# Two attention heads side by side in TensorE's columns, and one weighting for both

## The chip, the cores and the metric

The kernel runs on one core of a Trainium2 chip. Its engines are TensorE (PE; its weight loads are PEld), VectorE (DVE), ScalarE (ACT), GpSimd (POOL) and SyncE (SP), which here only issues transfers. The metric is the device time of one execution in microseconds.

## The reference, cut to what matters

A stack of four layers of graph attention or convolution and expert networks is computed on 3125 nodes with 256 features. The change is in the first attention of layer 2's graph part, with four heads of 64 channels, and it touches the attention in layer 0's expert part (four heads of 4 channels) through code that both share.

```
h = (x @ W).reshape(n, H, C)                    # H = 4, C = 64
e = leaky_relu(es[src] + ed[dst], 0.2)
p = exp(e - segment_max(e, dst)[dst])
z = segment_sum(p, dst)
out = segment_sum(h[src] * (p / z[dst])[:, :, None], dst)
```

## The kernel before

The kernel treats attention as dense. A table holds, for every pair of a source node and a destination node, how many edges join them; 25 tiles of 128 nodes make the padded 3200. In a tile of scores the 128 partitions are sources and up to 512 columns are destinations, so the segment sum is a matmul: `h` of one source tile as weights, the weighted exponentials streaming through.

The function is `attend_heads`, called by `gat`, for layer 2 with the tag l2g_a (`ch + 1` = 65 wide: 64 channels of a head and a column of ones, whose sum is the total `z`) and for layer 0 with the tag l0f_gat (5 wide, `slim`). A **span** is a pair of heads (`per` = 2) and up to four destination tiles. l2g_a has 14 spans, 7 for each pair of heads; the last of each seven is 128 columns wide, the others 512. A span has 25 **batches**, one for each source tile, of two **units**, one for each head. (In layer 0 there are 8 spans of 16 batches.)

What each engine does in turn of its own instruction stream, which sets the order:

- TensorE, step b: for both heads the scores of batch b in a bank of `z` (L1430; 6 rows at partitions 0 and 32; five banks, so unit u waits for the exponential of unit u - 5), then the second part of batch b - 1's scores (L1439; 9 rows at partitions 64 and 96, after ScalarE's ReLU), then the sums of batch b - `lag` (L1450, lag 4). A float32 matmul shows as two passes, each with its weight load, so the sums of a batch are four passes. After the sums of t = 3 and t = 6 it turns the old span's sums back (`turn_back`, L1415), head 0 and then head 1, both through the one bank `misc`; the second waits until VectorE has read the first. Four batches ahead of a new span it turns the "tops" for it (`turn_tops`, L1406).
- ScalarE, step b: ReLU of both units of b in place (L1487), at the turn of a span the flattening of head 0 (a copy of its sums to SBUF, L1475), the exponential of unit 0 of b - 1 (L1498) into a ring `p` of 12 tiles, the flattening of head 1, the exponential of unit 1.
- VectorE, unit by unit: the weighting p = min(p, 1) * counts (L1547); at units 16 to 18 of a span the three parts of the old span's finish for head 0 (add, reciprocal, product: L1528, L1531, L1535), at units 22 to 24 those for head 1; and, spread evenly, the looks (L1516): a maximum over 3200 columns that a later span's tops need, two for each destination tile, so up to 8 in a span.
- SyncE fetches counts and masks ahead, ten and two deep. GpSimd builds the tops of the next span.

In l2g_a both heads' sums are [65, n] in banks of their own (`acc[0:65, h]`). In layer 0's stage head h stands at partitions 32h to 32h + 5 of its bank.

## Time and profile before

| | |
|---|---|
| time, three runs | 5535.16, 5538.3, 5543.15 us; median 5538.3 |
| profiled execution | 5540.65 us, its span 5538.5 us |
| mean granted TensorE clock | 0.892 |
| TensorE busy | 4345.2 us (78% of the span) |
| VectorE busy | 3239.0 us (58%) |
| ScalarE busy | 2114.2 us (38%) |
| l2g_a, sums and scores | 3051 to 3860 us, 809 us |
| layer 0's stage of the same function | 1355 to 1650 us, 295 us |

The page follows the time of the program's slowest core, here the only one. Busy shares are means over stages with very different limits, so they are read by stretch. Lengths of matmuls overlap; how fast they follow each other is read from their starts.

### The profile page before, as it was taken

To read this page: it belongs to the slowest core of one execution; us is meant where nothing else is said; L and a number is where in the kernel's file an instruction comes from. 1 tells how busy PE (TensorE), PEld (TensorE's weight loads), DVE (VectorE), ACT (ScalarE), POOL (GpSimd) and SP (SyncE) were. 2 spreads that over 40 slices of the span, in tenths; PEclk is the share of its full clock that TensorE was granted. 3 is DMA by queue.
4 is the path that set the end of the run, shared out by engine and by line. 5 is a ranking of instruction groups with operands and counts; after the bars stand their busy time and mean duration, and the time that the engine had idled before them with its cause. 6 is when DMAs were issued, how large, how long until landed. Compare 5 with 4: busy or idle time off the path is not lost. (4 is left out here: it accounts for less than half of the span.)

```text
span 5538.5 us, 59101 instructions
## 1 busy us (share of the span) xinstructions
PE 4345.2 (78%) x18690; PEld 2859.3 (52%) x18690; DVE 3239.0 (58%) x6093; ACT 2114.2 (38%) x4158; POOL 1233.8 (22%) x1488
## 2 busy tenths in 40 slices
PE   1447559976874989799997998999697596989677
PEld 1335447763114767677774223223576464757466
DVE  7867461126977479621115998995797245453533
ACT  0003232125881055422223887888455111021322
POOL 1577777700300010000000112110011210000055
PEclk9968789996877999889998998999899698999889
DMA  8205441144535655400002443443453334644077
GB/s 347 121 1 177 138 146 49 39 142 161 167 107 180 211 187 190 115 1 0 0 0 87 152 160 126 160 160 95 158 192 113 122 111 138 200 145 152 24 211 216
DMA packets 453232, 720.19 MB, mean 130 GB/s; under 512 B 113846, under 2 KB 255538, under 8 KB 446940
## 3 DMA queue, kind: packets, MB, share of 16 engines
q1 hardware_dynamic: 402124, 674.29, 36.6%
q0 software_dynamic: 31152, 22.08, 1.6%
q10 hardware_dynamic: 19680, 20.48, 1.2%
q8 instruction: 132, 2.16, 0.2%
q14 instruction: 144, 1.18, 0.1%
HBM read 587.11 MB, written 134.25 MB: 130 GB/s over the span
## 5 line engine op out<-in xcount | busy, mean ns | idle before, releaser
L1450 PE MATMUL l2g_a_agg_acc<-all_x,l2g_a_h 128*65 128x512 f32 (+1 forms) x1400 | 644.6, 585 | 23.8 <-ACT l2g_a_agg_flat L1475 21.1
L428 POOL DMA_INDIRECT table<-first_count,first_cell x416 | 451.6, 1085 | 283.8 <-DVE first_cell L376 148.8
L1547 DVE SCALAR_TENSOR_TENSOR all_x<-all_x,l2g_a_agg_counts 128x512 f32<-128x512 f32 (+1 forms) x700 | 405.0, 627 | 121.5 <-ACT all_x L1498 121.2
L1487 ACT ACTIVATE l2g_a_agg_z<-l2g_a_agg_z 128x512 f32<-128x512 f32 (+1 forms) x700 | 344.3, 538 | 141.2 <-PE l2g_a_agg_z L1430 115.9
L2030 DVE SCALAR_TENSOR_TENSOR all_x<-l1f_moe_py,l1f_gate,all_x 128x256 f32 x200 | 96.7, 484 | 439.8 <-PE l1f_moe_py L1987 439.8
L1498 ACT ACTIVATE all_x<-l2g_a_agg_z 128x512 f32<-128x512 f32 (+1 forms) x700 | 353.7, 569 | 0.1
L883 PE MATMUL l3g_agg_acc<-l3g_agg_halves,l3g_agg_exact 128*128 128x512 f32 x1250 | 304.2, 398 | 51.7 <-DVE l3g_agg_exact L936 46.7
L1450 PEld LDWEIGHTS l2g_a_agg_acc<-all_x,l2g_a_h 128*65 128x65 f32 x1400 | 169.6, 144 | 284.9 <-issue 205.2
L2014 ACT ACTIVATE l1f_moe_hid<-l1f_moe_ph,l1f_vec 128x640 f32<-128x640 f32 x160 | 141.3, 883 | 417.2 <-PE l1f_moe_ph L2001 417.2
L1681 PE MATMUL l1g_gat_agg_acc<-l1g_gat_h,l1g_gat_agg_p 128*128 128x257 f32 x1250 | 282.3, 386 | 21.1 <-DVE l1g_gat_agg_p L1768 14.2
L1681 PE MATMUL l2g_b_agg_acc<-l2g_b_h,l2g_b_agg_p 128*128 128x257 f32 x1250 | 283.4, 387 | 19.6 <-DVE l2g_b_agg_p L1768 12.8
L883 PEld LDWEIGHTS l3g_agg_acc<-l3g_agg_halves,l3g_agg_exact 128*128 128x128 f32 x1250 | 237.4, 191 | 114.2 <-DVE l3g_agg_exact L936 47.9
L428 POOL DMA_INDIRECT table<-all_count,all_cell x256 | 255.4, 998 | 86.8 <-issue 83.7
L1681 PEld LDWEIGHTS l2g_b_agg_acc<-l2g_b_h,l2g_b_agg_p 128*128 128x128 f32 x1250 | 237.9, 193 | 62.6 <-DVE l2g_b_agg_p L1768 20.1
L1681 PEld LDWEIGHTS l1g_gat_agg_acc<-l1g_gat_h,l1g_gat_agg_p 128*128 128x128 f32 x1250 | 236.7, 192 | 63.9 <-DVE l1g_gat_agg_p L1768 21.9
L2110 DVE TENSOR_TENSOR l0f_moe_part<-l0f_moe_py,l0fw_b 128x256 f32<-128x256 f32 x100 | 42.5, 425 | 305.8 <-PE l0f_moe_py L2087 305.8
L936 DVE TENSOR_SCALAR l3g_agg_exact<-l3g_agg_counts 128x640 fp32r<-128x640 f32 x250 | 123.3, 493 | 147.4 <-PE l3g_agg_acc L883 141.7
L1043 PE MATMUL l0g_agg_acc<-l0g_agg_halves,l0g_agg_exact 128*128 128x512 f32 x575 | 141.5, 402 | 70.6 <-DVE first_z L1081 70.5
L1016 ACT ACTIVATE l0g_agg_mask<-l0g_agg_pt,first_unit 128x512 bf16<-128x512 f32 (+3 forms) x175 | 101.6, 637 | 242.4 <-PE l0g_agg_pt L1065 236.0
L1547 DVE SCALAR_TENSOR_TENSOR l0f_gat_agg_p<-l0f_gat_agg_p,l0f_gat_agg_counts 128x512 f32<-128x512 f32 x256 | 163.1, 685 | 43.7 <-ACT l0f_gat_agg_p L1498 43.7
L2001 PE MATMUL l1f_moe_ph<-l1f_xt,l1f_w 128*128 x640 | 184.3, 442 | 0.0
L1987 PE MATMUL l1f_moe_py<-l1f_w,l1f_moe_hid 128*128 128x256 f32 x800 | 179.7, 380 | 5.3 <-ACT l1f_moe_hid L2014 5.3
(804 smaller groups left out, 9110.2 us busy)
## 6 DMA issues: line engine op xcount, KB each, us to landing
l3g_agg_counts<-table SPq DMA_DIRECT2D x250, 320.0 KB, 3.5
l2g_a_agg_counts<-table SPq DMA_DIRECT2D x300, 256.0 KB, 4.4
table<-counting_eye_rows SPq DMA_DIRECT2D x25, 1600.0 KB, 37.3
l0g_agg_counts<-table SPq DMA_DIRECT2D x125, 320.0 KB
l1g_agg_counts<-table SPq DMA_DIRECT2D x125, 320.0 KB, 3.4
l2g_a_mask<-far SPq DMA_DIRECT2D x50, 800.0 KB, 4.4
l1g_gat_agg_counts<-table SPq DMA_DIRECT2D x150, 256.0 KB, 3.8
l2g_b_agg_counts<-table SPq DMA_DIRECT2D x150, 256.0 KB, 4.0
```

What stands on the lines that cost most here:

```text
L428: pool.indirect_dma_start(self.table, bass.IndirectOffsetOnAxis(ap=self.cell[:, b, p:p + 1], axis=0), self.count(b, p), None, bounds_check ...
L883: last = pe.matmul(acc[:, to % n_banks, :], exact[:, i % n_exact, j * P:(j + 1) * P], halves[:, k, :], start=(k == 0), stop=False, skip_gr ...
L936: dve.tensor_scalar(exact[:, i % n_exact, :], counts[:, i % n_ring, :], WHOLE, None, ALU.min).then_inc(counts_set, 1)
L1043: last = pe.matmul(acc[:, j, :], exact[:, i % n_exact, j * P:(j + 1) * P], halves[:, k, :], start=(kk == 0), stop=end, skip_group_check=True)
L1450: pe.matmul(to, rhs(t, r * per + h), p[:, u % n_p, 0:n], start=(t == 0), stop=(t == nt - 1), skip_group_check=True).then_inc(summed, 1)
L1487: act.activation(z[:, u % nz, 0:n], z[:, u % nz, 0:n], ACT.Relu, scale=1.0 - SLOPE).then_inc(bent, 1)
L1498: act.activation(p[:, u % n_p, 0:n], z[:, u % nz, 0:n], ACT.Exp).then_inc(exp_ready, 1)
L1547: dve.scalar_tensor_tensor(out=w, in0=w, scalar=1.0, in1=counts[:, b % n_counts, 0:n], op0=ALU.min, op1=ALU.mult).then_inc(weighted, 1)
L1681: last = pe.matmul(acc[:, j, 0:width], p[:, u % n_p, j * P:(j + 1) * P], rhs(t, 0), start=(t == 0), stop=(t == nt - 1), skip_group_check=True)
L1987: last = pe.matmul(py[:, ny % 4, 0:D], hid[-1][:, e % nh[-1], k, tt * P:(tt + 1) * P], last_w[:, e, k, :], start=(k == 0), stop=(k == k_la ...
L2001: last = pe.matmul(ph[:, nb % 2, j, 0:half], w[:, e, k, m * P:(m + 1) * P], rhs, start=(k == 0), stop=(k == kk - 1))
L2014: act.activation(hid[kind][:, e % nh[kind], m, :].rearrange("p (j n) -> p j n", j=2), ph[:, nb % 2, :, 0:half], func, bias=bias[:, e, m:m ...
```

## The change

For l2g_a (`whole`, which is `not slim`): the sums of head 0 and head 1 are matmuls of 64 weight columns into partitions 0 to 63 and 64 to 127 of one bank. The totals are matmuls with the column of ones alone, collected over two batches: four of them, at partitions 0, 32, 64 and 96 of a second bank, after the odd batches (and two after the 25th). They read `p` again, so ScalarE also waits for `totalled` before it reuses a tile of the ring. Both banks are flattened at full height once both heads' sums and the totals are done, and TensorE starts a new span's sums only after both. Turning back goes by halves of two destination tiles: for each tile a transpose of the sums and a product of the totals with `picks`, a [128, 2] tile of zeros and ones, which adds the even and the odd batches' totals. The finish of a half makes two products, one a head. GpSimd prepares `picks` ahead of its first tops, TensorE clears the second bank once.

For both callers: VectorE waits for both heads' exponentials and weights them in one instruction over [128, 2, n], the counts read twice.

```diff
@@ attend_heads
-        flat = s.sb("flat", [64 if slim else width, 1 if slim else per, 512])
+        flat = s.sb("flat", [64 if slim else P, 1 if slim else 2, 512])
+        picks = None if slim else s.sb("picks", [P, per])
@@ gpsimd
+                else:
+                    pool.memset(picks[:], 0.0).then_inc(cols_set, 1)
+                pool.wait_ge(cols_set, 3)
                 pool.memset(cols[:, :, 0:2, 0:3], 1.0).then_inc(cols_set, 1)
+                for k in range(0 if slim else 2 * per):
+                    pool.wait_ge(cols_set, 4 + k)
+                    pool.memset(picks[32 * k:32 * k + 1, k % per:k % per + 1], 1.0).then_inc(cols_set, 1)
@@ tensor
+                        for i, j in enumerate(tiles_of(sp, k)):
+                            pe.transpose(misc[:, i * P:(i + 1) * P], flat[:, 0, j * P:(j + 1) * P], c.ident[:])
+                            last = pe.matmul(misc[:, 2 * P + i * per:2 * P + (i + 1) * per], flat[:, 1, j * P:(j + 1) * P], picks[:],
+                                             start=True, stop=True, skip_group_check=True)
...
+                def add_up(b):
+                    sp, t, r, t0, n = batch(b)
+                    for h in range(per):
+                        u = b * per + h
+                        pe.wait_ge(weighted, u + 1)
+                        if t == 0 and sp:
+                            pe.wait_ge(flat_ready, sp * per)
+                        pe.matmul(acc[f * h:f * (h + 1), 0, 0:n], rhs(t, r * per + h)[:, 0:f], p[:, u % n_p, 0:n], start=(t == 0),
+                                  stop=(t == nt - 1), skip_group_check=True).then_inc(summed, 1)
+                    if t % 2 == 0 and t < nt - 1:
+                        return
+                    for back in range(t % 2, -1, -1):
+                        for h in range(per):
+                            at, u = 32 * (per * ((t - back) % 2) + h), (b - back) * per + h
+                            last = pe.matmul(acc[at:at + 1, 1, 0:n], rhs(t - back, r * per + h)[:, f:f + 1], p[:, u % n_p, 0:n],
+                                             start=(t - back < 2), stop=(t - back >= nt - 2), skip_group_check=True)
+                    last.then_inc(totalled, 1)
@@ scalar
+                        act.wait_ge(summed, (sp + 1) * nb * per)
+                        act.wait_ge(totalled, (sp + 1) * -(-nb // 2))
...
+                                if whole:
+                                    act.wait_ge(totalled, totals_at((u - n_p) // per))
@@ vector
-                        for h in range(nh):
-                            last = dve.tensor_tensor(out(t0, m, r * per + k + h), sums[:, h, :, 0:f],
+                        for h in range(per):
+                            last = dve.tensor_tensor(out(first, m, r * per + h), sums[:, h, :, 0:f],
                                                      over_last(total[:, h, 0:m], f), ALU.mult)
...
-                    dve.wait_ge(exp_ready, u + 1)
                     if u % per == 0:
+                        dve.wait_ge(exp_ready, u + per)
                         dve.wait_ge(counts_in[b % n_counts], 16 * (b // n_counts + 1))
-                    w = p[:, u % n_p, 0:n]
-                    dve.scalar_tensor_tensor(out=w, in0=w, scalar=1.0, in1=counts[:, b % n_counts, 0:n], op0=ALU.min,
-                                             op1=ALU.mult).then_inc(weighted, 1)
+                        w = p[:, u % n_p:u % n_p + per, 0:n]
+                        dve.scalar_tensor_tensor(out=w, in0=w, scalar=1.0, in1=over_mid(counts[:, b % n_counts, 0:n], per),
+                                                 op0=ALU.min, op1=ALU.mult).then_inc(weighted, per)
```

## Rows read from the trace of the kernel before

**Rows 1.** The page, its list of the costliest groups of instructions.
```profile
L1450 PE MATMUL l2g_a_agg_acc<-all_x,l2g_a_h 128*65 128x512 f32 (+1 forms) x1400 | 644.6, 585 | 23.8 <-ACT l2g_a_agg_flat L1475 21.1
```

**Rows 2.** Busy time by stretch: PE, PEld, DVE, ACT, POOL; granted clock, DMA.
```profile
3051.00:3860.00 809.00, 751.08 (x2930) 222.60 (x2927) 701.32 (x951) 666.98 (x1428) 125.38 (x195) 0.94 0.42 141
3111.00:3174.80 63.80, 59.34 (x213) 15.91 (x212) 58.83 (x73) 52.88 (x104) 8.78 (x15) 0.95 0.45 155
```

**Rows 3.** Timeline, steady state: start us, length us, engine, line, what.
```profile
3301.96 0.39 PE L1430 MATMUL l2g_a_agg_z<-l2g_a_agg_top_rows,l2g_a_src_rows 6*128 6x512 bf16 x2
...
3301.97 0.39 PE L1439 MATMUL l2g_a_agg_z<-l2g_a_agg_top_rows,l2g_a_src_rows 9*128 9x512 bf16 x2
...
3302.29 1.93 PE L1450 MATMUL l2g_a_agg_acc<-all_x,l2g_a_h 128*65 128x512 f32 x4
3302.39 1.07 ACT L1487 ACTIVATE l2g_a_agg_z<-l2g_a_agg_z 128x512 f32<-128x512 f32 x2 [1.06 <-PE l2g_a_agg_z L1430]
...
3302.77 0.14 PEld L1450 LDWEIGHTS l2g_a_agg_acc<-all_x,l2g_a_h 128*65 128x65 f32 x1 [0.29 <-DVE all_x L1547]
3303.20 0.14 PEld L1450 LDWEIGHTS l2g_a_agg_acc<-all_x,l2g_a_h 128*65 128x65 f32 x1 [0.29 <-issue]
3303.36 1.09 ACT L1498 ACTIVATE all_x<-l2g_a_agg_z 128x512 f32<-128x512 f32 x2
...
3304.15 0.39 PE L1430 MATMUL l2g_a_agg_z<-l2g_a_agg_top_rows,l2g_a_src_rows 6*128 6x512 bf16 x2
```

**Rows 4.** Timeline, the turns of two spans.
```profile
3104.64 4.29 DVE L1547 SCALAR_TENSOR_TENSOR all_x<-all_x,l2g_a_agg_counts 128x512 f32<-128x512 f32 x7
...
3108.66 0.39 PE L1430 MATMUL l2g_a_agg_z<-l2g_a_agg_top_rows,l2g_a_src_rows 6*128 6x512 bf16 x2
...
3110.79 3.58 PE L1450 MATMUL l2g_a_agg_acc<-all_x,l2g_a_h 128*65 128x512 f32 x4 [1.73 <-ACT l2g_a_agg_flat L1475]
3111.01 0.60 ACT L1475 ACTIVATE l2g_a_agg_flat<-l2g_a_agg_acc 65x512 f32<-65x512 f32 x1
...
3116.33 1.29 DVE L1547 SCALAR_TENSOR_TENSOR all_x<-all_x,l2g_a_agg_counts 128x512 f32<-128x512 f32 x2 [1.58 <-ACT all_x L1498]
...
3172.45 0.39 PE L1430 MATMUL l2g_a_agg_z<-l2g_a_agg_top_rows,l2g_a_src_rows 6*128 6x512 bf16 x2
```

**Rows 5.** Timeline, the finish of half a span and what follows.
```profile
3124.56 3.48 DVE L1516 CUSTOM_DVE_ANT_0 l2g_a_junk<-l2g_a_es_own,l2g_a_mask 128x3200 bf16<-128x3200 f32 x1
...
3127.97 0.69 DVE L1547 SCALAR_TENSOR_TENSOR all_x<-all_x,l2g_a_agg_counts 128x512 f32<-128x512 f32 x1
...
3130.48 0.43 PE L1415 MATMUL l2g_a_agg_misc<-all_ident,l2g_a_agg_flat 65*128 65x65 f32 x4 [2.73 <-DVE l2g_agg L1535]
...
3130.84 0.39 PE L1430 MATMUL l2g_a_agg_z<-l2g_a_agg_top_rows,l2g_a_src_rows 6*128 6x512 bf16 x2
...
3132.88 1.29 DVE L1547 SCALAR_TENSOR_TENSOR all_x<-all_x,l2g_a_agg_counts 128x512 f32<-128x512 f32 x2 [1.95 <-ACT all_x L1498]
...
3134.64 0.43 PE L1430 MATMUL l2g_a_agg_z<-l2g_a_agg_top_rows,l2g_a_src_rows 6*128 6x512 bf16 x2
```

**Rows 6.** Timeline, GpSimd at the start of the stage.
```profile
3035.97 0.12 POOL L1370 MEMSET l2g_a_agg_cols<- 128x24 f32 x1
```

**Rows 7.** Timeline, the narrow form of the loop in layer 0.
```profile
1500.99 1.03 PE L1450 MATMUL l0f_gat_agg_acc<-l0f_gat_agg_p,l0f_gat_h 128*5 128x512 f32 x4
1501.90 1.17 ACT L1498 ACTIVATE l0f_gat_agg_p<-l0f_gat_agg_z 128x512 f32<-128x512 f32 x2
...
1502.64 0.39 PE L1430 MATMUL l0f_gat_agg_z<-l0f_gat_agg_top_rows,l0f_gat_src_rows 6*128 6x512 bf16 x1 [0.30 <-ACT l0f_gat_agg_p L1498]
```

**Rows 8.** Groups by shape, VectorE in layer 2's second attention: x count, busy us, mean ns.
```profile
L1768 DVE SCALAR_TENSOR_TENSOR l2g_b_agg_p<-l2g_b_agg_p,l2g_b_agg_counts 128x1024 f32<-128x1024 f32 x60 | 73.1, 1219 | 0.0
...
L1768 DVE SCALAR_TENSOR_TENSOR l2g_b_agg_p<-l2g_b_agg_p,l2g_b_agg_counts 128x512 f32<-128x512 f32 x30 | 20.5, 684 | 0.0
```

**Rows 9.** Busy time by stretch, one span of layer 0's stage.
```profile
1468.00:1506.90 38.90, 32.35 (x137) 5.32 (x136) 37.92 (x54) 33.54 (x69) 10.83 (x17) 0.82 0.49 164
```

More of the change, by code:

```diff
@@ L1316, in attend_heads @@
     f = width - 1
-    w_back = 64 if slim else width
+    whole = not slim
+    halves = 2
     def batch(b):
@@ L1323, in batch, with totals_at, tiles_of @@
         return sp, t, r, t0, m * P
+    def totals_at(b):
+        sp, t = divmod(b, nb)
+        return sp * -(-nb // 2) + t // 2 + 1
+    def tiles_of(sp, k):
+        m = spans[sp][2]
+        return range(2 * k, 2 * k + 2) if 2 * k + 2 <= m else range(m - 1, m)
     with Scope(nc, tag) as s:
@@ L1409, in turn_back @@
                 def turn_back(sp, k):
-                    pe.wait_ge(flat_ready, (sp + 1) * per if slim else sp * per + k + 1)
+                    pe.wait_ge(flat_ready, (sp + 1) * per)
                     pe.wait_ge(tops_copied, min(sp + 2, len(spans)))
@@ L1413, in turn_back @@
                         pe.wait_ge(back_read, sp * backs + k)
-                    for j in range(spans[sp][2]):
-                        last = pe.transpose(misc[:, j * w_back:(j + 1) * w_back], flat[0:w_back, k, j * P:(j + 1) * P],
-                                            c.ident[0:w_back, 0:w_back])
-                    last.then_inc(back_ready, 1)
+                    if slim:
+                        for j in range(spans[sp][2]):
+                            last = pe.transpose(misc[:, j * 64:(j + 1) * 64], flat[0:64, 0, j * P:(j + 1) * P], c.ident[0:64, 0:64])
+                    else:
+                        for i, j in enumerate(tiles_of(sp, k)):
+                            pe.transpose(misc[:, i * P:(i + 1) * P], flat[:, 0, j * P:(j + 1) * P], c.ident[:])
+                            last = pe.matmul(misc[:, 2 * P + i * per:2 * P + (i + 1) * per], flat[:, 1, j * P:(j + 1) * P], picks[:],
+                                             start=True, stop=True, skip_group_check=True)
+                    last.then_inc(back_ready, 1)
+                def add_up(b):
[16 more added lines that the diff above has]
+                if whole:
+                    pe.matmul(acc[:, 1, :], c.zero[0:1, 0:P], c.zero[0:1, 0:512], start=True, stop=True, skip_group_check=True)
                 turn_tops(0)
@@ L1443, in _ @@
                         sp, t, r, t0, n = batch(b - lag)
-                        for h in range(per):
+                        if whole:
+                            add_up(b - lag)
+                        for h in range(per if slim else 0):
                             u = (b - lag) * per + h
@@ L1470, in flatten @@
                     n = spans[sp][2] * P
[L1471 removed]
+                    if slim:
+                        act.wait_ge(summed, (sp + 1) * nb * per - (per - 1 - h))
+                    else:
+                        act.wait_ge(summed, (sp + 1) * nb * per)
+                        act.wait_ge(totalled, (sp + 1) * -(-nb // 2))
                     if sp:
[L1473 to L1474 removed]
+                        act.wait_ge(back_ready, sp * backs)
+                    rows = slice(32 * h, 32 * h + width) if slim else slice(0, P)
                     act.activation(flat[rows, 0 if slim else h, 0:n], acc[rows, h, 0:n], ACT.Copy).then_inc(flat_ready, 1)
@@ L1520, in finish @@
                     r, t0, m = spans[sp]
-                    nh = per if slim else 1
                     done = 2 * (sp * backs + k)
-                    pitch = 32 if slim else width
-                    sums = misc[:, 0:m * nh * pitch].rearrange("p (j h w) -> p h j w", j=m, w=pitch)
-                    tot = total[:, 0:nh, 0:m]
+                    first = t0
+                    if slim:
+                        sums = misc[:, 0:m * per * 32].rearrange("p (j h w) -> p h j w", j=m, w=32)
+                        totals = sums[:, :, :, f]
+                    else:
+                        first, m = t0 + tiles_of(sp, k)[0], len(tiles_of(sp, k))
+                        sums = misc[:, 0:m * P].rearrange("p (j h w) -> p h j w", j=m, w=f)
+                        totals = misc[:, 2 * P:2 * P + m * per].rearrange("p (j h) -> p h j", h=per)
+                    tot = total[:, :, 0:m]
                     if part == 0:
                         dve.wait_ge(back_ready, sp * backs + k + 1)
-                        dve.tensor_scalar(tot, sums[:, :, :, f], eps, None, ALU.add).then_inc(fin, 1)
+                        dve.tensor_scalar(tot, totals, eps, None, ALU.add).then_inc(fin, 1)
                     elif part == 1:
```

15 lines of the change are left out of this document (6 added, 9 removed).

## The prediction

> **What bounds the kernel now.** I read the page first: its list of groups puts the sums of "l2g_a", layer 2's four-head attention, on top [rows 1]. Then the sums by stretch: that stage takes 809 of 5538.5 us, TensorE busy 751 and VectorE 701 of them, and in one full span of its loop (3111.0 to 3174.8) both stand at 59 of 63.8 us [rows 2]. Neither is the bound alone, so shares can't price the change; the timeline has to.
>
> In the steady state [rows 3] a batch (one source tile, both heads) repeats every 2.19 us on TensorE (scores at 3301.96 and 3304.15). The four score matmuls start together, the sums 0.32 later; their passes start 0.48 and 0.43 apart (weight loads at 3302.77 and 3303.20), and from the third pass to the next scores it is 0.95: 0.43 + 0.52. VectorE's weightings start 0.602 apart ((4.29 - 0.68)/6 [rows 4]), 1.20 a batch, and a search for a maximum (a "look") takes 3.41 us to the next instruction (3124.56 to 3127.97 [rows 5]). A full span with 8 looks and two finishes (about 0.47 each, worked out from the same stretch) needs 25 x 1.20 + 8 x 3.41 + 0.94 = 58.4 us of VectorE; TensorE needs 25 x 2.19 = 54.8.
>
> Such a span is one path in three segments, and they add up to it:
> A, the turn: from the last scores ahead of the flattening (3108.66) through two ReLUs, the flattening of head 0, an exponential, the flattening of head 1, the sums (1.73 us idle ahead of them) and the next scores, to the first weighting these feed (3116.33): 7.67 us. About 1.6 of it is low clock: the four passes take 3.58 us where they take 1.93 at the full one [rows 3, 4].
> B: VectorE weights batches 4 to 9, with two looks between, and finishes half of the old span; TensorE waits 2.73 us for that before it may turn the other half, and new scores come at 3130.84: 14.51 us [rows 4, 5].
> D: 18 batches at TensorE's pace, one of them at low clock (3.79 instead of 2.19, 3130.84 to 3134.64) and one with 0.43 of turning, to the next turn at 3172.45: 41.61 us [rows 4, 5].
> 7.67 + 14.51 + 41.61 = 63.8, the whole span. TensorE's pace sets two thirds of it, VectorE a quarter.
>
> **The change, part by part.** Durations are of the profiled execution (span 5538.5, its own time 5540.65; the median of the three runs is 5538.3, within 0.05%), so differences go straight onto the median.
>
> *Sums side by side.* 64 columns for head 0 beside 64 for head 1 replace two matmuls of 65. No row shows such a pair. The layer 0 stage has its two heads in different groups of 32 columns: its four passes take 1.03 us where the 65-wide ones take 1.93 [rows 3, 7], 0.9 less, two pass lengths saved. I take the same here, sums 0.86 us instead of 1.71 a batch; the other end is no overlap, 1.71.
>
> *Totals apart.* Each head's total becomes a matmul of one column, four of them every second batch in four groups of 32 columns. All four at once cost one matmul, two passes, 0.86 us; two by two, 1.71. Four such streams are in no row; the nearest are the four scores that start together, in four row groups [rows 3], and the pair of rows 7. I take 0.86 and 0 to 0.1 for going over to another division of the array (0.52 against 0.43 ahead of the scores [rows 3]).
>
> The Trainium skill, "TensorE: Matmul & The Clock Gate", section "Measured speedup vs the span model", has three column tiles side by side at 2.38 times one, not 3. The pair in rows 7 loses next to nothing, and no row has three or four. An estimate by that page, a fifth lost on the totals, would make the sum some 30 us longer.
>
> *New pace in D.* In an even batch TensorE has 0.32 + 0.86 + 0.1 = 1.28 us of work, but head 1's scores need a free one of five banks, so the exponential of head 0 of two batches before: from the scores 0.43 to the ReLU, 0.97 to the exponential [rows 3], 0.68 to the scores it frees (1501.90 to 1502.64 is 0.74, with exponentials that are 0.08 a pair longer [rows 3, 7]): 2.07 us. The odd batch, with the totals: 0.32 + 4 x 0.43 + 0.1 to 0.2 = 2.14 to 2.24. Two batches: 4.21 to 4.31, against 4.38. The overlap gives 0.85 a batch; totals and banks take nearly all of it back. Nine pairs gain 0.6 to 1.5 us, the 25th batch's own totals cost 0.15, the low-clock batch (four slow passes either way) stays: D -0.9, from -0.4 to -1.4.
>
> *A.* Both flattenings must now end before the first sum, and VectorE waits for both exponentials. Scores to the second flattening 2.35 [rows 4], its length 0.60, 0.15 to the sums, these to the scores 0.96 (1.8 at low clock), then 0.43 + 0.97 + 0.48 + 0.61 to the end of the second exponential: 6.6 us, or 7.4 at low clock, against 6.1 and 7.67. TensorE idles 2.8 us there instead of 1.73, so I expect low clock: A -0.1, ends +0.5 and -1.
>
> *One weighting for two heads.* 128x1024 takes 1219 ns where 128x512 takes 684 [rows 8]: 0.535 more, so 1.13 instead of 1.20 a batch, 0.07 saved. It counts where VectorE sets the pace. In B four batches save 0.27. But the finish's last part then stands behind both heads of batch 9, and is two instructions: from the look's end to the turning 1.13 + 0.29 + 1.13 + 0.48 + 0.15 = 3.2 us against 2.51 (3127.97 to 3130.48 [rows 5]). B +0.4. In layer 0's stage VectorE is busy 37.9 of 38.9 us of a span of 16 batches [rows 9]; there 1.1 a span is on the path, less 0.3 for waiting on the second exponential: six spans with looks, -5, and nothing in the two without.
>
> *Rest.* GpSimd clears one more tile and writes four ones in a chain ahead of the first tops: five times about 0.24 (a write takes 0.12 [rows 6], and I allow as much for each chained wait), +1.2. The last totals and two more small products: +0.8. TensorE's clearing of a bank lies under GpSimd's work (else 0.3); ScalarE's new waits are met, as the ring of 12 is freed five batches on while TensorE's order holds the exponentials to four. The two short spans gain about 1 together. In the two spans with few looks the later finish costs what D gives.
>
> Sum: ten spans at -0.1 + 0.4 - 0.9 = -0.6 make -6, layer 0 -5, short spans -1, ends +2: -10. Small stalls that I don't see are likelier than small gains, so I say -8: **5530 us**, no change: a difference under 0.2% (11 us) can't be told from none on this kernel.
>
> **Rivals.**
> R1, slower: the sums keep TensorE at work 2.6 of 4.3 us, before 3.4 of 4.4, and the clock does as in layer 0's stage: granted 0.82 there, 0.95 here [rows 2, 9]. A batch more at low clock costs 1.6 us (3.79 - 2.19 [rows 5]); two more in each of 12 spans +38, of which VectorE hides some: 5568. It decides from one a span on. For it: the longer idle time in A; against: in D the idle pieces are 0.7 us. Chance 0.14.
> R2, slower: the columns don't overlap. Heads one after the other: even batch 2.14, odd 3.05, 5.2 for two against 4.38, D +7; in B TensorE then needs 7 x 2.6 = 18 us against 14.9, +3.5; 12 spans, +100 to +130: 5650. Totals two by two make 2.07 + 3.05, nearly the same. Against: rows 7. Chance 0.12. A part of it, totals a quarter of the way from 0.86 to 1.71: 0.2 on 150 batches, +30: 5560, chance 0.06; the Trainium skill's figure above comes out there.
> R3, faster: VectorE's need is what counts (58.4 to 56.9 us), and TensorE's relief also takes away gaps like the 1.58 ahead of 3116.33 [rows 4]: -3 a span, 5500. For it: both engines at 59 of 63.8 [rows 2]. Against: the banks hold D. Chance 0.18.
> My forecast: 0.50, by itself 5515 to 5547.
>
> Faster: R3 and a third of mine, 0.34. Slower: R1, R2 and the edge of mine, 0.29. No change: 0.37. The range 5500 to 5580 leaves out R2's 0.12 and the far edge of R3.
>
> **What would show it.** The two heads' sums starting within 10 ns of each other, four totals likewise every second batch; scores alternately 2.1 and 2.2 us apart, the even ones waiting for an exponential; weightings 1.13 apart; a VectorE gap of about 3 us after the finish (1.95 before [rows 5]); a granted clock of 0.92 or more. I am wrong if totals cost over 0.9 us, if the clock falls below 0.9, or if D's pace is under 2.0 us, so that the chain through the banks doesn't hold.

## The result and the profile after

| | before | after |
|---|---|---|
| median | 5540.73 us | 5610.7 us (5601.27 to 5615.02, four runs) |
| ratio | | 1.0125, 95% interval 1.0107 to 1.0142 |
| profiled execution, span | 5540.65, 5538.5 us | 5601.27, 5599.5 us |
| granted clock | 0.892 | 0.888 |

The change costs 70 us by the medians and 60.6 by the two profiled executions; the forecast was -8. The page of after, with its list of groups:

```profile
span 5599.5 us, 61572 instructions
...
PE 4312.8 (77%) x20147; PEld 2807.9 (50%) x20147; DVE 3212.6 (57%) x5643; ACT 2102.2 (38%) x4158; POOL 1292.2 (23%) x1493
...
L1602 DVE SCALAR_TENSOR_TENSOR all_x<-all_x,l2g_a_agg_counts 128x1024 f32<-128x1024 f32 (+1 forms) x350 | 379.4, 1107 | 199.3 <-ACT all_x L1548 111.0
...
L1448 PE MATMUL l2g_a_agg_acc<-all_x,l2g_a_h 128*64 128x512 f32 (+1 forms) x1400 | 385.1, 631 | 35.4 <-ACT l2g_a_agg_flat L1523 32.6
...
L1455 PE MATMUL l2g_a_agg_acc<-all_x,l2g_a_h 128*1 128x512 f32 (+1 forms) x1400 | 190.5, 601 | 0.0
```

TensorE and VectorE both have less to do (-32 and -26 us), and the time is longer. TensorE's sums went from 644.6 us [rows 1] to 385.1 + 190.5 with the totals. So what was added is waiting. The stage's window as in rows 2, now for after, and then the last of its 14 spans, after and before:

```profile
3047.50:3919.20 871.70, 732.93 (x4381) 172.26 (x4378) 684.86 (x628) 657.34 (x1427) 154.35 (x195) 0.89 0.40 131
...
3885.20:3918.40 33.20, 30.19 (x298) 14.31 (x298) 10.65 (x30) 17.91 (x88) 0.00 (x0) 0.54 0.10 27
```
```profile
3837.50:3859.50 22.00, 20.16 (x190) 14.01 (x190) 11.87 (x50) 17.53 (x88) 0.00 (x0) 1.00 0.14 39
```

From the first scores to the last sum the stage takes 879.7 us where it took 817.0: +62.7, all of the profiled difference. Eight full spans, the 2nd to 5th and the 9th to 12th, give +4.35 each on average, 35 in all; the first span gives +6.3, the last +10.9 (at a granted clock of 0.54 instead of 1.00), the other four together +11. GpSimd's same 195 instructions take 154.35 us instead of 125.38 [rows 2].

**The steady state.** Two batches of after in its timeline, to be held against [rows 3]:

```profile
3409.61 0.39 PE L1472 MATMUL l2g_a_agg_z<-l2g_a_agg_top_rows,l2g_a_src_rows 6*128 6x512 bf16 x2
...
3411.00 1.09 ACT L1548 ACTIVATE all_x<-l2g_a_agg_z 128x512 f32<-128x512 f32 x2
...
3411.66 0.39 PE L1472 MATMUL l2g_a_agg_z<-l2g_a_agg_top_rows,l2g_a_src_rows 6*128 6x512 bf16 x1 [0.33 <-ACT all_x L1548]
...
3411.98 1.08 PE L1448 MATMUL l2g_a_agg_acc<-all_x,l2g_a_h 128*64 128x512 f32 x4
...
3412.99 1.04 PE L1455 MATMUL l2g_a_agg_acc<-all_x,l2g_a_h 128*1 128x512 f32 x8
...
3413.96 0.39 PE L1472 MATMUL l2g_a_agg_z<-l2g_a_agg_top_rows,l2g_a_src_rows 6*128 6x512 bf16 x2
```

Here the forecast holds. The even batch takes 2.05 us (3409.61 to 3411.66) and ends with a wait for an exponential, the bank. The odd one takes 2.30: sums 1.01, totals 0.97. Four sum passes and eight passes of totals each follow one another as two would: the starts of the two heads' sums lie 6 ns apart, those of four totals 6 to 7 ns. Two batches are 4.35 against 4.38.

**The turn and the finish**, one full span of after (3244.70 to 3311.26, 66.56 us), to be held against [rows 4, 5]. The columns are as in the timeline; the last bracket is the engine's idle time and what ended it.

```profile
3244.70 0.39 PE L1472 MATMUL l2g_a_agg_z<-l2g_a_agg_top_rows,l2g_a_src_rows 6*128 6x512 bf16 x2
...
3247.82 1.17 PE L1448 MATMUL l2g_a_agg_acc<-all_x,l2g_a_h 128*64 128x512 f32 x4 [2.73 <-ACT l2g_a_agg_flat L1523]
...
3251.50 1.23 DVE L1602 SCALAR_TENSOR_TENSOR all_x<-all_x,l2g_a_agg_counts 128x1024 f32<-128x1024 f32 x1 [1.50 <-issue]
...
3257.22 0.33 PE L1436 MATMUL l2g_a_agg_misc<-all_ident,l2g_a_agg_flat 128*128 128x128 f32 x1
...
3257.89 0.39 PE L1472 MATMUL l2g_a_agg_z<-l2g_a_agg_top_rows,l2g_a_src_rows 6*128 6x512 bf16 x2
...
3260.46 1.23 DVE L1602 SCALAR_TENSOR_TENSOR all_x<-all_x,l2g_a_agg_counts 128x1024 f32<-128x1024 f32 x1 [1.82 <-ACT all_x L1548]
...
3265.01 0.08 DVE L1566 DVE_READ_ACCUMULATOR2_ANT l2g_a_smax<- 128x1 f32 x1
...
3268.22 0.45 PE L1436 MATMUL l2g_a_agg_misc<-all_ident,l2g_a_agg_flat 128*128 128x128 f32 x1 [4.57 <-DVE l2g_agg L1590]
...
3269.35 0.60 PE L1472 MATMUL l2g_a_agg_z<-l2g_a_agg_top_rows,l2g_a_src_rows 6*128 6x512 bf16 x2
...
3272.15 1.23 DVE L1602 SCALAR_TENSOR_TENSOR all_x<-all_x,l2g_a_agg_counts 128x1024 f32<-128x1024 f32 x1 [4.07 <-issue]
...
3311.26 0.39 PE L1472 MATMUL l2g_a_agg_z<-l2g_a_agg_top_rows,l2g_a_src_rows 6*128 6x512 bf16 x2
```

A is 3244.70 to 3251.50 = 6.80, B to the scores at 3269.35 = 17.85, D to 3311.26 = 41.91. B has two new pieces. At 3260.46 VectorE has run out of exponentials for 1.82 us: the scores they need were issued behind a longer odd batch and the turning back of the first half. (Six of the eight spans have this gap; the 3rd and the 10th have one of 0.8.) From the look's end (3265.01) to the turning back of the second half it is 3.21 us, as forecast (3.2), but TensorE has then stood for 4.57 us (2.73 in [rows 5]), comes back at the 1.2 GHz level, and needs 1.13 for the turning where the rows of before have 0.36. The clock is about half of that: the same turning of the first half, at the 2.4 GHz level, takes 0.67 (3257.22 to 3257.89), and the rest is the new form of the work. VectorE stands 4.07 after the finish (1.95 before).

**A chain that the prediction left out.** GpSimd builds the tops of the next span. Its timeline ahead of the end of the first span, after and then before, and TensorE's wait for it in after:

```profile
3081.83 1.06 POOL L1402 TENSOR_TENSOR l2g_a_agg_top<-l2g_a_agg_top,l2g_a_agg_high 128x8 f32<-128x8 f32 x1
3082.96 3.33 POOL L1403 CAST l2g_a_agg_mid<-l2g_a_agg_top 128x8 bf16<-128x8 f32 x1
3086.36 3.36 POOL L1408 COPY l2g_a_agg_cols<-l2g_a_ed_parts 128x8 f32<-128x8 f32 x3
3089.78 3.34 POOL L1409 CAST l2g_a_agg_cols<-l2g_a_agg_high 128x8 f32<-128x8 bf16 x1
3093.18 0.20 POOL L1410 CAST l2g_a_agg_cols<-l2g_a_agg_mid 128x8 f32<-128x8 bf16 x1
...
3093.77 1.12 PE L1423 MATMUL l2g_a_agg_misc<-all_ident,l2g_a_agg_cols 128*128 128x128 f32 x4 [6.04 <-POOLq L1412]
```
```profile
3083.75 0.54 POOL L1386 CAST l2g_a_agg_mid<-l2g_a_agg_top 128x8 bf16<-128x8 f32 x1
3084.36 1.75 POOL L1391 COPY l2g_a_agg_cols<-l2g_a_ed_parts 128x8 f32<-128x8 f32 x3
3086.17 0.54 POOL L1392 CAST l2g_a_agg_cols<-l2g_a_agg_high 128x8 f32<-128x8 bf16 x1
3086.77 0.54 POOL L1393 CAST l2g_a_agg_cols<-l2g_a_agg_mid 128x8 f32<-128x8 bf16 x1
3087.39 3.34 POOL L1394 TENSOR_TENSOR l2g_a_agg_cols<-l2g_a_agg_top,l2g_a_agg_mid 128x8 f32<-128x8 f32 x1
```

Each of these writes at most 8 elements a partition. One takes 0.20 us by itself, mostly 0.54 beside VectorE's 684 ns weightings and 1.06 beside the 1219 ns ones, and 3.33 beside a look of 3.4 us. It isn't so for each: of the 104 that lie beside a 1219 ns weighting in this stage of after, 30 still take 0.2. As a rule GpSimd gets through about one instruction for each of VectorE's. That is what "SBUF — State Buffer", section "SBUF: two separate sides", of the Trainium skill states: a VectorE instruction with two SBUF inputs and a GpSimd instruction that reads SBUF share a pair of ports, which whichever starts first holds for its whole length. The weighting and the look both have two such inputs, and these rows agree.

### The profile page after: what moved, and what is told of

Its sections match the earlier page's. It is cut to its first block and busy times, and to the rows that moved or that the text cites. A ratio compares the mean times of both kernels' runs of the same rounds, so it can differ in the third digit from the quotient of the medians.

```text
span 5599.5 us, 61572 instructions
## 1 busy us (share of the span) xinstructions
PE 4312.8 (77%) x20147; PEld 2807.9 (50%) x20147; DVE 3212.6 (57%) x5643; ACT 2102.2 (38%) x4158; POOL 1292.2 (23%) x1493
## 5 line engine op out<-in xcount | busy, mean ns | idle before, releaser
L1602 DVE SCALAR_TENSOR_TENSOR all_x<-all_x,l2g_a_agg_counts 128x1024 f32<-128x1024 f32 (+1 forms) x350 | 379.4, 1107 | 199.3 <-ACT all_x L1548 111.0
L1448 PE MATMUL l2g_a_agg_acc<-all_x,l2g_a_h 128*64 128x512 f32 (+1 forms) x1400 | 385.1, 631 | 35.4 <-ACT l2g_a_agg_flat L1523 32.6
L1472 PE MATMUL l2g_a_agg_z<-l2g_a_agg_top_rows,l2g_a_src_rows 6*128 6x512 bf16 (+1 forms) x700 | 187.0, 390 | 44.2 <-ACT all_x L1548 43.5
L1472 PEld LDWEIGHTS l2g_a_agg_z<-l2g_a_agg_top_rows,l2g_a_src_rows 6*128 6x128 bf16 x700 | 46.0, 92 | 345.4 <-ACT all_x L1548 193.7
L1455 PE MATMUL l2g_a_agg_acc<-all_x,l2g_a_h 128*1 128x512 f32 (+1 forms) x1400 | 190.5, 601 | 0.0
## 6 DMA issues: line engine op xcount, KB each, us to landing
table<-counting_eye_rows SPq DMA_DIRECT2D x25, 1600.0 KB, 37.3
```

Of the source, the lines that this page charges most:

```text
L1448: pe.matmul(acc[f * h:f * (h + 1), 0, 0:n], rhs(t, r * per + h)[:, 0:f], p[:, u % n_p, 0:n], start=(t == 0), stop=(t == nt - 1), skip_grou ...
L1455: last = pe.matmul(acc[at:at + 1, 1, 0:n], rhs(t - back, r * per + h)[:, f:f + 1], p[:, u % n_p, 0:n], start=(t - back < 2), stop=(t - bac ...
L1472: pe.matmul(z[:, u % nz, 0:n], src_rows[at:at + 6, r, t * P:(t + 1) * P], top_rows[at:at + 6, sp % 2, 0:n], start=True, stop=False, skip_g ...
L1602: dve.scalar_tensor_tensor(out=w, in0=w, scalar=1.0, in1=over_mid(counts[:, b % n_counts, 0:n], per), op0=ALU.min, op1=ALU.mult).then_inc( ...
```

## The experiments

All kernels at a glance. A, B and D are means over the eight full spans named above (six with eight looks of their own, two with three to five), worked out from the starts of the same instructions as in the prediction; where the two heads' scores start apart, the later one counts for the end of B and of D. With the second turning back at batch 9, its 0.4 to 0.7 us lie in D and no longer in B. "Stage" is the profiled execution's time from the first scores of l2g_a to its last sum, "last" its 14th span, and the last column the part of the stage, up to its last scores, at the 1.2 GHz level. The medians of before beside the experiments were 5534.91 to 5539.01 us, and each ratio is against its own. Ratios that differ by less than about 0.003 can't be told apart.

| kernel | median | ratio, 95% | stage | A | B | D | last | 1.2 GHz |
|---|---|---|---|---|---|---|---|---|
| before | 5540.73 | | 817.0 | 6.97 | 14.67 | 41.18 | 22.3 | 103 |
| after | 5610.7 | 1.0125 [1.0107, 1.0142] | 879.7 | 7.49 | 17.63 | 42.04 | 33.2 | 204 |
| weighting_only | 5579.93 | 1.0079 [1.0062, 1.0096] | 858.0 | 7.27 | 15.08 | 41.89 | 28.7 | 146 |
| two_weightings | 5595.86 | 1.0113 [1.0096, 1.0129] | 871.7 | 7.09 | 16.98 | 42.63 | 32.6 | 206 |
| no_totals | 5580.37 | 1.0089 [1.007, 1.0108] | 852.4 | 7.25 | 15.94 | 41.72 | 26.6 | 369 |
| finer_flat | 5589.31 | 1.0094 [1.0077, 1.0111] | 860.4 | 6.19 | 16.64 | 41.99 | 30.4 | 198 |
| after_turn9 | 5605.1 | 1.0117 [1.01, 1.0134] | 870.6 | 7.16 | 12.53 | 46.82 | 31.6 | 191 |
| before_turn9 | 5503.11 | 0.9936 [0.992, 0.9953] | 779.3 | 6.47 | 11.57 | 40.71 | 21.3 | 74 |
| early_looks | 5622.43 | 1.0146 [1.0128, 1.0163] | 878.4 | 7.50 | 17.95 | 42.26 | 31.1 | 216 |
| apart_turn9 | 5508.62 | 0.9948 [0.9931, 0.9965] | 790.4 | 5.31 | 12.47 | 41.75 | 29.7 | 87 |
| turn9_early | 5530.5 | 0.9985 [0.9976, 0.9995] | 793.4 | 7.00 | 11.95 | 41.00 | 31.6 | 100 |
| flat_first | 5486.74 | 0.9907 [0.989, 0.9923] | 764.7 | 6.09 | 10.07 | 41.81 | 20.2 | 55 |
| joint_early | 5491.32 | 0.9921 [0.9905, 0.9938] | 761.4 | 6.64 | 10.81 | 40.22 | 21.3 | 43 |
| filler | 5614.77 | 1.0144 [1.0127, 1.0161] | 883.6 | 7.49 | 17.64 | 42.05 | 36.5 | 204 |
| b_t9_e34 | 5495.14 | 0.9922 [0.991, 0.9934] | 771.9 | 6.54 | 11.31 | 40.72 | 21.3 | 63 |
| b_all_apart | 5484.78 | 0.9903 [0.9889, 0.9917] | 759.7 | 6.45 | 9.71 | 41.73 | 20.2 | 44 |
| b_all_joint | 5487.19 | 0.9902 [0.9887, 0.9916] | 747.8 | 5.92 | 10.05 | 40.68 | 20.2 | 52 |
| a_all_joint | 5508.55 | 0.9943 [0.993, 0.9955] | 765.2 | 5.74 | 11.17 | 40.76 | 29.1 | 79 |

**Which half costs.** weighting_only is the kernel before with the joint weighting:

```diff
-                    dve.wait_ge(exp_ready, u + 1)
                     if u % per == 0:
+                        dve.wait_ge(exp_ready, u + per)
...
+                        w = p[:, u % n_p:u % n_p + per, 0:n]
```

> The kernel before with the joint weighting alone. Theory L: the finish later by 0.4 and the next weighting by 0.5 in each of 12 spans, less 0.07 a batch where VectorE is behind: 5540 to 5555. Theory T: 5530 to 5540, faster by VectorE's saving. Theory V: 5600 or more.

two_weightings is the changed kernel with that hunk turned back:

```diff
-                        dve.wait_ge(exp_ready, u + per)
+                    dve.wait_ge(exp_ready, u + 1)
...
+                    w = p[:, u % n_p, 0:n]
```

> The changed kernel with VectorE's part undone: each head weighted by its own instruction as soon as its exponential is there; TensorE's part stays. Theory L (the loss sits in the two places of a span where TensorE and VectorE wait for each other in a ring, the turn and the finish, and waiting for both heads lengthens the ring): the finish comes half a batch sooner and batch 10's first weighting too, 1 to 2 us a span, 5585 to 5600 us. Theory T (the totals' matmuls are the price and VectorE is only hit by them): 5605 to 5620, as VectorE needs 0.07 us a batch more. Theory V (the joint weighting is the whole loss): back to 5540.

Measured: the joint weighting alone costs 45 us, the layout alone 61, both 70. They don't add up, which fits with waits that they share. two_weightings came inside theory L's range; weighting_only lies between theory L (at most 5555) and theory V (at least 5600), so none of the three had its cost. In it, 17.8 of the 41 us by which the stage grew are in two spans of 14 (+8.6 in the first, +9.2 in the sixth), where TensorE waits for the tops; there GpSimd's chain runs so:

```profile
3084.48 1.06 POOL L1385 TENSOR_TENSOR l2g_a_agg_top<-l2g_a_agg_top,l2g_a_agg_high 128x8 f32<-128x8 f32 x1
3085.61 1.06 POOL L1386 CAST l2g_a_agg_mid<-l2g_a_agg_top 128x8 bf16<-128x8 f32 x1
3086.74 5.62 POOL L1391 COPY l2g_a_agg_cols<-l2g_a_ed_parts 128x8 f32<-128x8 f32 x3
...
3093.56 3.34 POOL L1393 CAST l2g_a_agg_cols<-l2g_a_agg_mid 128x8 f32<-128x8 bf16 x1
```

In two_weightings GpSimd's instructions take 0.54 again, and the step with the turning of the tops falls from 9.46 to 3.67 us in the first span.

**What the totals cost.** no_totals issues the totals' matmuls for the last batch of a span alone, so the other 24 are missing from the sum it divides by:

```diff
-                    for back in range(t % 2, -1, -1):
+                    if t == nt - 1:
                         for h in range(per):
```

> The changed kernel leaves out the totals' matmuls of all batches but the 25th of each span (so the division is by a wrong total, to which 1.0 is added against zero); heads side by side and joint weighting stay. Theory T: the overlap's 0.85 us a batch comes through and the kernel is clearly faster than before, 5500 or less. Theory L: the free bank still holds every batch at 2.05 us, so the two-batch pace is 4.10 instead of 4.36, 2.4 us a span, and what totals add in the ring of the finish (about 2 us) goes too; 5540 to 5560, no better than before, in spite of half the TensorE time for sums.

Measured: 5580, 30 us less than after by the medians, 27 by the stage, and outside both theories' numbers. B falls by 1.7: the gap of 1.8 us in which VectorE had no exponentials is gone. D falls by 0.3 only. The granted clock is 0.79 (0.89 in after), and GpSimd's time has grown from 154 to 206 us:

```profile
3060.00:3900.00 840.00, 653.36 (x3019) 168.03 (x3017) 677.97 (x628) 647.71 (x1418) 206.13 (x195) 0.79 0.41 135
```

What holds D is mostly that second number. TensorE now comes to the turning of the tops before GpSimd has them, in ten spans and for 49 us in all (two spans and 11 us in after), as here:

```profile
3542.69 1.11 PE L1423 MATMUL l2g_a_agg_misc<-all_ident,l2g_a_agg_cols 128*128 128x128 f32 x4 [7.72 <-POOLq L1412]
```

Of nine full spans (the eight and the 8th), D takes 46.4 and 46.8 us in the two that wait 7.8 and 7.7 us there, 41.6 to 43.4 in five that wait 2.1 to 4.3, and 37.7 and 37.3 in the two that don't wait, the 5th and the 12th. Less the wait, all nine lie between 37.3 and 39.5, though from 4 to 21 us of them are at 1.2 GHz; an estimate from this spread is that the clock is worth some 2 us of a D. The two spans that don't wait take 61.3 and 60.7 us as a whole, where after takes 68.1 and 68.0 and before 62.2 and 63.5: with the tops in time the totals are worth some 7 us a span, more than the 30 us show. The low clock of the rival R1 is there (369 us of the stage, 204 in after, 103 in before), but it isn't what keeps this kernel from being fast.

**The turn.** finer_flat lets the first sums wait for the flattening of their own bank, and the first totals for the other's:

```diff
-                            pe.wait_ge(flat_ready, sp * per)
+                            pe.wait_ge(flat_ready, (sp - 1) * per + 1)
...
+                    if t == 1 and sp:
+                        pe.wait_ge(flat_ready, sp * per)
```

> The changed kernel, but TensorE waits only for the flattening of the sums' bank ahead of a span's first sums, and for that of the totals' bank ahead of its first totals. Theory L: the turn shortens by 0.9 us in each of 13 spans, 5595 to 5602, and low clock after it becomes rarer. Rival: VectorE's queue is behind at the turn and takes the gain, 5610.

A falls by 1.3, the stage by 19 us and the median by 21, a little more than expected: the wait for both flattenings, which the change added, is worth between a fifth and a third of the loss (the intervals of the two ratios just overlap).

**The place of the finish.** The second turning back moves from batch 6 to batch 9, the second half's finish 12 units back, in the changed kernel (after_turn9) and in the kernel before (before_turn9):

```diff
-                        if sp >= 1 and t in range(3, 3 + 3 * backs, 3):
-                            turn_back(sp - 1, t // 3 - 1)
+                        if sp >= 1 and t in range(3, 3 + 6 * backs, 6):
+                            turn_back(sp - 1, t // 6)
...
-                        if at >= 0 and at // 6 < backs and at % 6 < 3:
-                            finish(sp - 1, at // 6, at % 6)
+                        if at >= 0 and at // 12 < backs and at % 12 < 3:
+                            finish(sp - 1, at // 12, at % 12)
```

> The changed kernel with the second turning back after the sums of t = 9 instead of t = 6, and its finish 12 units after the first instead of 6, so TensorE no longer arrives there before VectorE has read the bank. Theory L (the rings at the finish and the turn make the loss): segment B's wait of 4.6 us and the low clock behind it go; the 25 steps take 54.5, two turnings 1.3, the tops 0.6, the turn of the span 4: some 61 us a full span instead of 67.2, 5545 to 5560. Rival (VectorE's own work sets the span): 57 us of work against 67, so it gives no floor above 60 either, but if waits for exponentials only move elsewhere the span stays at 65 and the time at 5590.

> The kernel before with the same shift of the second turning back. Theory L: its ring at the finish costs 2.7 us of TensorE and one batch at low clock, 1.6, a full span; VectorE's 58.4 us then becomes the floor, so 60 us instead of 62.8, in 11 spans 25 to 35 us: 5505 to 5515. If it stays at 5535, the wait at the finish was only VectorE's lateness seen from TensorE's side.

B falls by 5.1 and 3.1 us. The kernel before gains 34 us, slightly more than expected. The changed one gains next to nothing, 5605, where theory L had 5545 to 5560 and its rival 5590, as D grows by 4.8: in seven spans, six of them among the eight, TensorE now waits 6.2 or 6.3 us for the tops, where it doesn't wait in after. One of these rows of after_turn9:

```profile
3169.02 1.11 PE L1423 MATMUL l2g_a_agg_misc<-all_ident,l2g_a_agg_cols 128*128 128x128 f32 x4 [6.30 <-POOLq L1412]
```

29 of GpSimd's instructions now last over 2.5 us, as beside a look, where in after 15 do. What the turn gave, GpSimd's chain took back, as in no_totals.

**Room for GpSimd's chain.** The looks come 12 units earlier, alone (early_looks), with the later turning back (turn9_early), and, without the earlier looks, both weightings apart with finer_flat and the later turning back (apart_turn9: the hunks above together):

```diff
-Looks(spans, per, nt, nt * per, 28 if per == 2 else 13,
+Looks(spans, per, nt, nt * per, 40 if ch == 64 else 28 if per == 2 else 13,
```

> The changed kernel with the looks 12 units earlier (two more ahead of the loop), so that GpSimd's chain for the next tops starts 6 batches sooner. Theory P (GpSimd is held while VectorE runs an instruction with two operands from SBUF, so the joint weighting stretches each link of its chain from 0.54 to 1.06 us and the first span's tops come 6.8 us late): the 9.5 us step of the first span falls to 2.9, nothing else changes but 3 us of earlier looks: 5602 to 5606 against 5611. Rival (the tops are late for another reason, such as a transfer): no change in that step.

> The changed kernel with the second turning back at t = 9 and the looks 12 units earlier. After the shift alone the step with the tops' turning took 9.7 us in seven spans, because GpSimd's chain had not ended. Theory P (each link of that chain is held by VectorE's joint weighting, and this had eaten the gain of the shift): these steps fall to 2.9, a full span from 66.5 to 60 us, the stage by 45 to 60 us, the time to 5550 to 5565. Rival (the wait only moves to a later place, such as the weightings): the span stays above 64.

> The changed kernel with three things mended: VectorE weights each head by itself, TensorE waits for each bank's flattening only where it writes that bank, and the second turning back stands at t = 9. Theory L: 25 steps 54.5, turnings and tops 1.9, turn of the span 3: 59.5 a full span, 5530 to 5540, level with the kernel before and behind that kernel with its own turning moved, as the pace of two batches (4.36 against 4.38) has nothing to give. If side by side is worth something once the rings are open: below 5510.

early_looks brings the tops' step from 9.46 to 2.89 us in the first span, as expected, and this span gets 7.6 us shorter. But the stage gets only 1.3 shorter, with B and D each a little longer and 216 us at 1.2 GHz, and the median is 12 us above after, not 5 to 9 below; in the profiled execution the program outside the stage took longer, and how much of that comes from the two looks that now lie ahead of the loop isn't separated. In after, then, this chain explains the first span's loss and little else. Together with the later turning back the earlier looks are worth 75 us: 5605.1 to 5530.5, better than the 5550 expected, and the step is 2.9 in all full spans where after_turn9 had 9.5 to 9.7. apart_turn9 reaches the same goal by taking away what holds GpSimd, and lands below the kernel before. At 5509 it is also just below the 5510 that its expectation set as a sign that side by side is worth something; before_turn9, with the old layout, is at 5503, so it is no such sign.

**Without the changed layout.** flat_first is before_turn9 with both flattenings ahead of the two ReLUs at the turn; joint_early is before_turn9 with the joint weighting and the looks 6 units earlier:

```diff
+                    if not slim and t == 0 and sp >= 1:
+                        flatten(sp - 1, 0)
+                        flatten(sp - 1, 1)
```
```diff
+Looks(spans, per, nt, nt * per, 34 if ch == 64 else 28 if per == 2 else 13,
```

> The kernel before with the second turning back at t = 9 and both flattenings ahead of the two ReLUs at the turn of a span. TensorE's 1.7 us wait at the turn and the low clock after it go. Where VectorE is the floor (58.4 us a span, spans with 8 looks) nothing comes of it; the five spans with fewer looks gain 2 to 3 us each: 5490 to 5498 against 5503. If it stays at 5503, the turn was covered in all of them.

> The kernel before with the second turning back at t = 9, the joint weighting and looks 6 units earlier. With the ring at the finish open, VectorE sets a full span (58.4 of 58.4 us), so its 0.07 us a batch should count at last: 56.9 to 57.5 a span, 10 to 15 us less than the shift alone, 5490, if GpSimd's chain is ready. If it is still held (its links at 1.06 us), the step with the tops' turning grows by 3 to 5 us and the time is 5515 or more.

flat_first takes 5487, a little below its range: it gains 1.1 to 2.9 us in four of the five spans with fewer looks and 0.8 in the other. joint_early takes 5491, as expected.

**Does either half cost in itself?** There are three moves: turning back at batch 9, looks 6 units earlier, flattenings first. b_t9_e34 takes the first two; it is joint_early with the heads weighted apart. b_all_apart and b_all_joint are the kernel before with all three moves and one or the other weighting. a_all_joint is the changed kernel with all three and the finer wait. The edits are those shown.

> The kernel before with the second turning back of the aggregates at batch 9 and the looks of layer 2 six units earlier, the two heads weighted apart. It differs from joint_early (ratio 0.9921) in the joint weighting alone. Theory A, the joint instruction costs by holding GpSimd (its operations last 0.54 us beside a 683 ns weighting and 1.06 us beside a 1217 ns one) and with the looks out of the way of GpSimd's chain this no longer sets the path: the joint weighting saves VectorE's 0.15 us per batch where VectorE is the bound (about 8 batches of a span, 9 spans) less its later start of 0.7 us per span, so this kernel takes 5488 to 5500 us, within 10 us of joint_early's 5491. Rival B, the joint weighting costs in itself, as weighting_only's +45 us says: this kernel takes 5450 to 5470 us.

> The kernel before with the turning back at batch 9, both flattenings ahead of the two ReLUs at the turn, and the looks of layer 2 six units earlier; heads weighted apart. flat_first without the earlier looks took 5486.7; its 64-column span kept a step of 7.71 us in which the turning of the tops waited for GpSimd behind a look. Theory A: the earlier looks take some 5 us of that away, so 5478 to 5484 us. Rival B, the earlier looks put their 3.3 us on another wait of GpSimd or VectorE: 5487 to 5500 us.

> The same kernel with both heads weighted by one instruction. Theory A (the joint weighting is about even once GpSimd's chain has room): within 8 us of b_all_apart, 5472 to 5490 us. Rival B (it costs in itself, some 3 us per span): 30 to 45 us above b_all_apart.

> The changed kernel (two heads side by side in the array's columns, joint weighting) with the same three moves, and with the first sums waiting only for the flattening of their own bank. Theory A, the changed layout costs through what its order of work does at the span's turn and through GpSimd's chain, and no longer when both have room: some 6 us per full span less than after, 5480 to 5510 us, within 20 us of b_all_joint. Rival B, the layout costs in every batch or at every turn: 5530 us or more, at least 50 us above b_all_joint.

All four came out at or next to where the theory of room had them (b_all_apart 0.8 us above its range, a_all_joint 21 us from b_all_joint instead of 20), and the rival, a price in itself of 30 to 50 us, falls. b_all_apart can't be told from flat_first, so with the heads weighted apart the earlier looks are worth nothing that shows. The joint weighting costs nothing any more: 5491 against 5495, 5487 against 5485, each inside the intervals. Within l2g_a it even gains 10.5 and 11.9 us (stages of 761.4 against 771.9, 747.8 against 759.7), of which layer 0's stage gives back 5.3 and 4.4 (by the same profiled executions, between which an unchanged stage of layer 0 differs by up to 3 us as well); what is left is too little for the intervals to tell. a_all_joint, with the changed layout, is 21 us slower than b_all_joint, where the layout alone cost 61: 8.9 of them are in the last span (29.1 against 20.2), most of the rest is 1.0 in each full span. So the layout still costs something, and gains nothing. In b_all_joint a full span is at VectorE's own need, as its window and VectorE's timeline show:

```profile
3246.45:3303.20 56.75, 56.08 (x216) 15.68 (x212) 56.72 (x48) 52.67 (x104) 18.26 (x15) 1.00 0.50 175
```
```profile
3239.63 3.48 DVE L1519 CUSTOM_DVE_ANT_0 l2g_a_junk<-l2g_a_es_own,l2g_a_mask 128x3200 bf16<-128x3200 f32 x1
...
3243.04 3.48 DVE L1550 SCALAR_TENSOR_TENSOR all_x<-all_x,l2g_a_agg_counts 128x1024 f32<-128x1024 f32 x3
3246.45 3.48 DVE L1519 CUSTOM_DVE_ANT_0 l2g_a_junk<-l2g_a_es_own,l2g_a_mask 128x3200 bf16<-128x3200 f32 x1
```

VectorE is busy 56.72 of 56.75 us, three weightings and a look in turn without a gap: R3's 56.9, reached, though not by this change. TensorE is busy 56.08, at a clock of 1.00. b_all_apart and b_all_joint (0.9903, 0.9902) beat before by 1.0% and after by 2.2%, and can't be told apart.

**The clock of the last span.** filler is the changed kernel with more matmuls in the narrow spans, written over by the next:

```diff
+                            for _ in range(3 if whole and n == P else 0):
+                                pe.matmul(z[:, u % nz, 0:n], src_rows[at:at + 6, r, t * P:(t + 1) * P],
+                                          top_rows[at:at + 6, sp % 2, 0:n], start=True, stop=False, skip_group_check=True)
```

> The changed kernel, in the two spans of 128 columns each first score matmul issued three times more with the same operands ahead of the real one, so that TensorE idles less. Theory C (the last span takes 33 instead of 22 us because its steps run at the low clock, 0.99 and 1.39 us against about 0.7 and 0.9): the clock stays up, the last span falls to 25 us or less, 8 us of the time. Rival (the steps are long from waits and more matmuls, whatever the clock): the span stays at 33 or grows.

The clock did not come back (204 us at 1.2 GHz, as in after) and the last span grew from 33.2 to 36.5. So that this span is slow for want of matmuls isn't shown. Nor is it the layout alone: weighting_only, with the old one, has 17 of its last span's 28.7 us at 1.2 GHz. Why this span falls to the low level in some kernels and not in others stays open.

## Why the prediction was wrong, point by point

- *Sums side by side, totals apart, new pace in D*: right in the mechanism. 2.05 and 2.30 us against 2.07 and 2.14 to 2.24; two batches 4.35, 0.04 over the forecast range, because changing the array's division costs about 0.1 twice (0.52 from sums to totals, 0.54 from totals to scores, 0.43 from pass to pass). The totals take 0.97 with both, over the 0.9 that the prediction named as a sign of being wrong. R2 is refuted. The Trainium skill's "TensorE: Matmul & The Clock Gate", section "Measured speedup vs the span model", has three strips at 2.38 times one; these rows, with two and with four strips in the passes of one, lose less than that.
- *D*: -0.9 forecast, +0.86 measured. The steady pace gains 0.03 a pair instead of 0.07 to 0.17, and the turning of tops takes 0.58 instead of 0.43. The largest part is the batch behind the finish, which the prediction had as slow before and after alike: it takes 4.19 us in after, at 1.2 GHz in all eight spans, and took 3.06 on average before. The 3.79 of [rows 5] is the worst of before's eight; two of them ran at the full clock (2.19) and three partly.
- *A*: -0.1 forecast, +0.5 measured, the upper end of its range. The idle 2.73 is the forecast 2.8; 1.2 GHz comes behind it: the sums at 3249.25 take 1.91 us where they take 1.08 in the steady state.
- *B*, the step that failed: +0.4 forecast, +3.0 measured, 24 of the stage's 62.7 us in eight spans. The wait for the finish was right (3.21 against 3.2). Left out were the 1.8 us in which VectorE lacks exponentials, because TensorE's odd batches had grown in a stretch where I let VectorE alone set the pace, and the longer turning back (+0.8, about 0.5 of it the 1.2 GHz level after 4.57 us of idling). no_totals removes the first (B -1.7); moving the turning back removes both (B -5.1, of which about 0.7 goes over into D).
- *One weighting for two heads*: duration right (1.13 to 1.14 apart). Its effect on GpSimd was not thought of at all: it is held twice as long for each of its instructions. That made the first span 6.3 us longer (with the looks earlier it is 7.6 shorter again) and, in weighting_only, the sixth 9 longer.
- *Layer 0*: -5 forecast, +1 measured. VectorE's busy time in a span with looks fell from 37.8 to 36.6 us, but it waits for the second exponential, mostly 1.0 or 1.1 us a time (for the first row here the profile names no exponential):

```profile
1475.20 1.23 DVE L1602 SCALAR_TENSOR_TENSOR l0f_gat_agg_p<-l0f_gat_agg_p,l0f_gat_agg_counts 128x1024 f32<-128x1024 f32 x1 [1.05 <-issue]
...
1495.50 1.23 DVE L1602 SCALAR_TENSOR_TENSOR l0f_gat_agg_p<-l0f_gat_agg_p,l0f_gat_agg_counts 128x1024 f32<-128x1024 f32 x1 [1.13 <-ACT l0f_gat_agg_p L1548]
```

- *Short spans*: -1 forecast for two; the last alone +10.9, almost all of it at 1.2 GHz.
- *R1* was the rival that came nearest in its number (5568). The low level did grow, 204 us instead of 103, and the granted clock of the whole, 0.888, is below the 0.9 that the prediction named as a sign. But it comes mostly behind the new waits, at the turn, the finish and the tops, and its own share of the 62.7 us isn't separated; the nearness of the number is partly luck. *R3* failed because VectorE's need was not what counted as long as waits at the turn stood in both kernels.
- *The chances*: R1's 0.14, R2's 0.12 and its part's 0.06 are 0.32 already, so "slower" had more than the 0.29 of the sum.

By kind: the summed mechanisms of steady work were right to 0.1 us a pair, and the loss is in the places where one engine waits for another, which no row of before shows in the new order.

## What to carry to other kernels

Follow every engine's chain past the change, also one that is idle 80% of the time: a VectorE instruction that gets longer can hold GpSimd's small ones, and these may feed the next stage. Where two engines are near their limits, work taken off both can make a kernel slower through a wait added at a turn; first give the turn room (here worth 54 us with the old layout and weighting, b_all_apart), then make the instructions cheaper. An experiment that takes work away can run into the next chain and show too little, as no_totals did: look for a new wait before you take its time as the price. Parts that cost 45 and 61 us alone and 70 together are likely to share a cause: undo the shared wait, then price them again.

## What the runs showed of the hardware

- GpSimd's instructions on 8 elements a partition take 0.20 us alone and mostly 0.54, 1.06 or 3.33 us by what VectorE runs beside them (0.68, 1.22, 3.4 us).
- Two strips of 64 columns and four of a single column, float32, overlap fully: 6 to 7 ns between starts, a group as long as one matmul. Going over to another division costs about 0.1 us (0.52 and 0.54 to the next start, against 0.43 from pass to pass).
- TensorE at 1.2 GHz for 103 us of the stage in before, 204 in after and 369 in no_totals; it stood there after 4.57 us without work, and one turning took 1.13 us where the same took 0.67 at 2.4 GHz.
